# Moving Q rows between the first K pairs in half as many DMA issues, and a constant fill moved from GpSimd to ScalarE

## The chip, the cores and the metric

The kernel runs on one core of a Trainium2 chip. The metric is device time in microseconds for one execution of the whole program, lower is better. Several executions are timed, and one more is taken with the hardware profiler.

## The reference

One layer in three parts, for 16 batches of 64 tokens with 256 features. The change touches only the first part, cross attention of the tokens to a context of 1601 rows per batch, with 16 heads of 16:

```python
q = _qdq(x) @ _qdq(wq).T + bq
kv = cond @ wkv.T + bkv
k, v = jnp.split(kv, 2, axis=-1)
...
attn = jax.nn.softmax(jnp.einsum('bnhd,bmhd->bhnm', q, k) * scale, axis=-1)
o = jnp.einsum('bhnm,bmhd->bnhd', attn, v).reshape(B, N, C)
out = _qdq(o) @ _qdq(wp).T + bp
```

Here x is the layer-normed token tensor and `_qdq` rounds to 8-bit steps by row. A gated delta-rule scan over the tokens and a mixture of 64 experts follow.

## The kernel before

The program is written by hand for each engine: every engine has its own list of instructions, and semaphores (`wait_ge`, `then_inc`) join them. Nothing reorders a list. SP is the engine that issues all DMAs; its list is a queue, so an issue that stands late in it starts late.

**Split numbers.** K and Q are made in f32 and kept as two f16 parts, high and low. A score is the sum of three products (`THIRDS`: high by high, high by low, low by high), laid under each other as three bands of 32 partitions, so that one matmul over 96 rows gives it. The 16 heads are handled as 8 pairs (`PAIRS`); a pair fills 32 rows (`PAIR_ROWS`).

**Moves.** K comes out of the projection in `k_hl[j][part]`, four pairs on 128 partitions for each of the two halves j (`CI` = 2). `move_k(b, j, u)` copies each pair's 32 rows three times into the bands of `kT[u]`: 3 DMAs a pair, 12 for one j, 100 KB each. Q comes out in `c.q_hl[part]` (tile name `v` in the profile, as it lies in the room of v), and `move_q(half)` copies one half of the tokens into `q_rows` in the same way: 3 DMAs for each of 8 pairs, 24 in all, 32 KB each. Half 0 holds batches 0 to 7, half 1 the others. All of these are copies from SBUF to SBUF.

**Two more rows.** `kT` has 98 rows: under the three bands lie two rows (`STACK` to `ROWS_K`) that hold a constant, `SHIFT_TWICE`, by which the softmax's row maximum is subtracted inside the matmul. They are filled once for each of the two buffers, 2 x 6404 elements of f32, L335 and L347.

**Start-up.** SP loads wq, x, wkvT, the biases, the context of batch 0, wp; then, when its f16 parts are made, the context of batch 1 (`reload`), into the same `raw` tile. VectorE quantises wq (`fake_quantise`, L89 to L101), takes the statistics of x (L69 to L74), normalises (L82) and quantises x. ScalarE scales the biases (L417, L418), moves wq's transpose (L420), converts wkv (L424), makes the standard deviation (L426) and converts the context of batch 0 to f16 (L430); GpSimd makes the low parts of that (L289, `ctx_lows`). TensorE projects K, then Q. After that `mask` on GpSimd (L284) multiplies the moved Q with a head mask into `qblk`, for which it waits until all DMAs of half 0 have landed; the scores (L601, with VectorE's maximum L474 behind each) wait for these masks. While GpSimd makes the low parts of batch 1, VectorE quantises wp, and TensorE works through five pairs of scores of batch 0, with the V projections between them (L587).

**The batch loop.** In batch b TensorE makes the second scores (L624), the product with V (L639), and the projection and first scores of what comes next. VectorE converts the context of batch b + 2 (L463), one piece after each pair, so its list waits there for the reload of that context.

Of the kernel before, what the change touches and what calls it, by code (L numbers as in the profile page):

```python
# [8 lines left out]
F32 = mybir.dt.float32  # L9
F16 = mybir.dt.float16  # L10
ACT = mybir.ActivationFunctionType
# [9 lines left out]
CI = DM // P  # L21
PAIRS = HEADS // 2
PAIR_ROWS = 2 * DH
THIRDS = ((0, 0), (0, 1), (1, 0))
# [5 lines left out]
SHIFT_TWICE = struct.unpack("f", struct.pack("I", 0x64006400))[0]  # L30
# [78 lines left out]
def attention(nc, io, c, t, rows_room, weights_room, bank):  # L109
# [11 lines left out]
    STACK = len(THIRDS) * PAIR_ROWS  # L121
    ROWS_K = STACK + 2
    K_MOVES = 16 * len(THIRDS)
    KCH = KROW * P
    with ExitStack() as ctx:
        def sb(name, shape, dt=F32):
            return ctx.enter_context(nc.sbuf_tensor(name, shape, dt))

        def sem(name):
            return ctx.enter_context(nc.semaphore(name))  # L130
# [7 lines left out]
        k_room = [sb(f"kT{u}", [ROWS_K, PAIRS * CTX], F16) for u in range(2)]  # L138
# [5 lines left out]
        q_rows = sb("q_rows", [STACK, PAIRS, TOK], F16)  # L144
# [17 lines left out]
        pool_done, dve_done, consts_ready = sem("q_pool_done"), sem("q_dve_done"), sem("consts_ready")  # L162
# [7 lines left out]
        rows_moved = [sem(f"rows_moved{half}") for half in range(2)]  # L170
# [7 lines left out]
        cleared, rows_cleared, late_cleared = sem("cleared"), sem("rows_cleared"), sem("late_cleared")  # L178
# [36 lines left out]
        @block.sync  # L215
        def _(sp):
            def load(b, j):
                sp.dma_start(raw[:, j, :], io["ctxT"][bass.ds(b, 1), j * P:(j + 1) * P, :]
                             .rearrange("o p m -> p (o m)")).then_inc(ctx_in[j], 16)

            def move_k(b, j, u):

                sp.wait_ge(k_low, b * KGROUPS + (j + 1) * NCH)
                for i in range(PAIRS // CI):
                    for third, (_, part) in enumerate(THIRDS):
                        sp.dma_start(kT[u][third * PAIR_ROWS:(third + 1) * PAIR_ROWS, j * (PAIRS // CI) + i, :],
                                     k_hl[j][part][i * PAIR_ROWS:(i + 1) * PAIR_ROWS, :]
                                     ).then_inc(k_moved[j * (PAIRS // CI) + i], 16)

            def reload(b, j):  # L230

                sp.wait_ge(ctx_low, (b - 1) * KGROUPS + (j + 1) * NCH)
                load(b, j)

            def move_q(half):

                sp.wait_ge(q_low, CI * (half + 1))
                for g in range(PAIRS):
                    j, i = divmod(g, PAIRS // CI)
                    own = slice(512 * half, 512 * half + 512)  # L240
                    for third, (part, _) in enumerate(THIRDS):
                        sp.dma_start(q_rows[third * PAIR_ROWS:(third + 1) * PAIR_ROWS, g, own],
                                     c.q_hl[part][i * PAIR_ROWS:(i + 1) * PAIR_ROWS, j, own]).then_inc(rows_moved[half], 16)

            sp.dma_start(wq, io["wq"].rearrange("(j p) i -> p j i", p=P)).then_inc(wq_in, 16)
            sp.dma_start(x, io["x"].rearrange("b t d -> (b t) d").rearrange("(n p) d -> p n d", p=P)).then_inc(x_in, 16)
            sp.dma_start(t.wkvT, io["wkvT"].rearrange("(j p) o -> p j o", p=P)).then_inc(wkv_in, 16)
            sp.dma_start(c.bk[:, :], io["bkvT"]).then_inc(b_in, 16)
            sp.dma_start(c.bq[:, :], io["bqT"]).then_inc(b_in, 16)
            for j in range(CI):  # L250
                load(0, j)
            sp.dma_start(wp, io["wp"].rearrange("(j p) i -> p j i", p=P)).then_inc(wp_in, 16)
            sp.dma_start(c.bv[:, :], io["bv"].partition_broadcast(P)).then_inc(bp_in, 16)
            sp.dma_start(c.bp[:, :], io["bp"].partition_broadcast(P)).then_inc(bp_in, 16)
            sp.wait_ge(consts_ready, 1)
            for third in range(1, len(THIRDS)):
                sp.dma_start(c.head_mask[third * PAIR_ROWS:(third + 1) * PAIR_ROWS, :], c.head_mask[0:PAIR_ROWS, :]
                             ).then_inc(mask_moved, 16)
            for j in range(CI):
                reload(1, j)  # L260
            move_k(0, 0, 0)
            move_q(0)
            move_k(0, 1, 0)
            move_q(1)
            for j in range(CI):
                reload(2, j)
            for b in range(1, BATCH):
                for j in range(CI):
                    move_k(b, j, b % 2)
                    if b < BATCH - 2:  # L270
                        reload(b + 2, j)
            sp.wait_ge(bp_in, 32)

        @block.gpsimd
        def _(pool):
# [56 lines left out]
                                               pattern=[[8, BATCH]], channel_multiplier=-1))  # L332
            pool.wait_ge(pool_done, last)
            pool.sem_inc(consts_ready, 1)
            pool.memset(k_room[0][STACK:ROWS_K, :].bitcast(F32), SHIFT_TWICE).then_inc(rows_cleared, 1)  # L335
            pool.wait_ge(rows_cleared, 1)
            for n in range(KGROUPS):
                ctx_lows(0, 0, n)
            pool.memset(v[0][:, :, :, DH:V_COLS], 1.0).then_inc(rows_cleared, 1)
            pool.wait_ge(mask_moved, 16 * (len(THIRDS) - 1))  # L340
            pool.wait_ge(rows_moved[0], 16 * len(THIRDS) * PAIRS)
            for q in range(2 * CI):
                mask(0, 0, q, True)
            for n in range(KGROUPS):
# [1 line left out]
            pool.wait_ge(ctx_low, 2 * KGROUPS)  # L346
            pool.memset(k_room[1][STACK:ROWS_K, :].bitcast(F32), SHIFT_TWICE).then_inc(late_cleared, 1)  # L347
            pool.wait_ge(late_cleared, 1)
            pool.wait_ge(rows_moved[1], 16 * len(THIRDS) * PAIRS)
            pool.memset(v[1][:, :, :, DH:V_COLS], 1.0).then_inc(late_cleared, 1)  # L350
            in_batches(batch)

# [1 line left out]
        def _(act):  # L354
# [56 lines left out]
            def q_highs(k):  # L411
                j, cols = q_part(k)
                act.wait_ge(q_ready, k + 1)
                act.activation(c.q_hl[0][:, j, cols], bank[k][:, :], ACT.Identity, bias=bq[:, j:j + 1]).then_inc(q_high, 1)

            act.wait_ge(b_in, 32)
            act.activation(bk[:, :], c.bk[:, :], ACT.Copy, scale=SPLIT).then_inc(b_scaled, 1)  # L417
            act.activation(bq[:, :], c.bq[:, :], ACT.Copy, scale=Q_SPLIT).then_inc(b_scaled, 1)  # L418
# [1646 lines left out]
```

## Time and profile before

| | us |
|---|---|
| median of 3 runs | 1565.47 |
| lowest and highest | 1562.04, 1569.66 |
| profiled execution | 1564.02 |
| its span (first to last instruction) | 1562.3 |
| TensorE busy | 1258.3 (81%) |
| VectorE busy | 1039.6 (67%) |
| ScalarE busy | 658.7 (42%) |
| GpSimd busy | 326.3 (21%) |

The span is what the trace covers; the time of the execution is slightly longer. Engines overlap, so the busy times do not add up to the span. Names in the rows: PE is TensorE, PEld its weight loads, DVE VectorE, ACT ScalarE, POOL GpSimd, SPq SP's queue of DMA issues. All times in the trace are counted from the start of the span.

### The profile page before, as it was taken

The numbers are of one execution on the slowest core, as the hardware profiler recorded it, in microseconds if no ns is written. First come the engines' busy times: TensorE is split into PE (matmuls) and PEld (weight loads), VectorE is DVE, ScalarE is ACT, GpSimd is POOL, SyncE is SP. The second block draws the span as 40 slices with busy tenths as digits, with TensorE's granted clock in tenths as the row PEclk, the third lists the DMA queues.
The fourth block names the chain that finished last, engine by engine and source line by source line (L and its number), as shares of the span: only waits on it lengthen the run. The fifth ranks groups of instructions, "written<-read, shape, count | busy, mean of one in ns | idle before, by whom it ended". The sixth has DMA issues, their size and how long they took to land. (4 is left out here: it accounts for less than half of the span.)

```text
span 1562.3 us, 35879 instructions
## 1 busy us (share of the span) xinstructions
PE 1258.3 (81%) x14310; PEld 838.0 (54%) x14310; DVE 1039.6 (67%) x2129; ACT 658.7 (42%) x1301; POOL 326.3 (21%) x404
## 2 busy tenths in 40 slices
PE   3589999999999999985900656678238999999998
PEld 2367777777777777764400233344134666666664
DVE  8456666666666666638499756766665666666665
ACT  3156666666666666660442300111023444444443
POOL 4322222222222222101039223445100000000000
PEclk9799999999999999997955757999568999999999
DMA  4344444344344433202000000000004333333332
GB/s 150 90 138 107 108 107 107 105 107 105 105 106 105 106 105 96 67 14 55 0 0 0 0 0 1 0 1 1 0 23 126 118 118 118 117 118 116 120 117 86
DMA packets 57010, 119.59 MB, mean 77 GB/s; under 512 B 14192, under 2 KB 27760, under 8 KB 56880
## 3 DMA queue, kind: packets, MB, share of 16 engines
q1 hardware_dynamic: 56880, 117.74, 27.3%
q8 instruction: 96, 1.57, 0.4%
q14 instruction: 34, 0.28, 0.1%
HBM read 74.94 MB, written 1.84 MB: 49 GB/s over the span
## 5 line engine op out<-in xcount | busy, mean ns | idle before, releaser
L474 DVE TENSOR_REDUCE mx<-bank 128x1 f32<-128x384 f32 (+1 forms) x512 | 283.0, 569 | 140.4 <-PE bank L601 139.9
L289 POOL TENSOR_TENSOR ctx<-rows_room,ctx 128x384 f16<-128x384 f32 (+1 forms) x128 | 121.0, 950 | 420.2 <-DVE ctx L463 413.2
L601 PE MATMUL bank<-kT,qblk 96*128 96x384 f16 (+1 forms) x512 | 171.4, 337 | 27.2 <-issue 21.4
L624 PE MATMUL bank<-qblk,kT 98*128 98x128 f16 (+1 forms) x1664 | 177.9, 220 | 9.2 <-ACT weights_room L382 6.8
L624 PEld LDWEIGHTS bank<-qblk,kT 98*128 98x128 f16 (+1 forms) x1664 | 125.4, 99 | 60.0 <-ACT qblk L387 9.6
L382 ACT ACTIVATE rows_room<-bank 128x384 f32<-128x384 f32 (+1 forms) x256 | 131.4, 515 | 38.5 <-PE bank L624 38.1
L382 ACT ACTIVATE weights_room<-bank 128x384 f32<-128x384 f32 (+1 forms) x256 | 129.7, 515 | 36.6 <-PE bank L624 35.7
L587 PE MATMUL bank<-wkvh,ctx 128*128 128x256 f16 (+1 forms) x832 | 144.1, 274 | 0.0
L1820 ACT ACTIVATE hidh<-hid 128x512 f16<-128x512 f32 x96 | 60.4, 629 | 197.9 <-DVE hid L1863 197.9
L468 DVE SCALAR_TENSOR_TENSOR kl<-bank,bk_scaled,kh 128x384 f16<-128x384 f32 (+1 forms) x128 | 80.7, 632 | 75.5 <-ACT kh L364 74.8
L581 PE MATMUL bank<-ctx,wkvh 128*128 128x384 f16 (+1 forms) x512 | 110.0, 337 | 9.0 <-POOL ctx L289 8.6
L1768 PE MATMUL bank<-xTh,wguh 128*128 128x512 f16 x384 | 114.9, 381 | 0.0
L1768 PE MATMUL bank<-xTh,wgul 128*128 128x512 f16 x384 | 114.7, 380 | 0.0
L1768 PE MATMUL bank<-xTl,wguh 128*128 128x512 f16 x384 | 114.7, 380 | 0.0
L1868 DVE TENSOR_TENSOR hidl<-hid,hidh 128x512 f16<-128x512 f32 x96 | 66.5, 693 | 66.8 <-ACT hidh L1820 66.8
L1855 DVE SCALAR_TENSOR_TENSOR upw<-bank,cw 128x512 f32<-128x512 f32 x96 | 66.4, 692 | 63.7 <-PE bank L1768 63.6
L364 ACT ACTIVATE kh<-bank,bk_scaled 128x384 f16<-128x384 f32 (+1 forms) x128 | 76.2, 595 | 74.0 <-PE bank L581 69.8
L1778 PE MATMUL bank<-wdh,hidh 128*128 128x256 f16 x384 | 104.7, 273 | 2.0 <-DVE hidl L1868 2.0
L370 ACT ACTIVATE v<-bank 128x512 f32<-128x512 f32 (+1 forms) x112 | 63.4, 566 | 98.4 <-PE bank L587 98.4
L1778 PE MATMUL bank<-wdl,hidh 128*128 128x256 f16 x384 | 104.7, 273 | 0.0
L1778 PE MATMUL bank<-wdh,hidl 128*128 128x256 f16 x384 | 104.7, 273 | 0.0
L587 PEld LDWEIGHTS bank<-wkvh,ctx 128*128 128x128 f16 (+1 forms) x832 | 82.7, 100 | 14.7 <-issue 0.3
(296 smaller groups left out, 2301.1 us busy)
## 6 DMA issues: line engine op xcount, KB each, us to landing
rows_room<-in_ctxT_dram SPq DMA_DIRECT2D x32, 800.5 KB, 5.1
kT<-kh SPq DMA_DIRECT2D x256, 100.1 KB, 2.5
cw<-cw_rows SPq DMA_DIRECT2D x192, 128.0 KB, 2.5
kT<-kl SPq DMA_DIRECT2D x128, 100.1 KB, 2.4
wgu<-in_guT_dram SPq DMA_DIRECT2D x48, 256.0 KB, 2.7
wd<-in_downT_dram SPq DMA_DIRECT2D x48, 128.0 KB, 2.6
q_rows<-v SPq DMA_DIRECT2D x48, 32.0 KB, 1.8
ctx<-in_x_dram SPq DMA_DIRECT2D x1, 1024.0 KB, 6.6
```

Of the source, the lines that this page charges most:

```text
L289: pool.tensor_tensor(ctx_hl[u][1][:, j, c0:c0 + w], raw[:, j, c0:c0 + w], ctx_hl[u][0][:, j, c0:c0 + w], ALU.subtract).then_inc(ctx_low, 1)
L364: act.activation(k_part(k, 0), prj[:, 0:w], ACT.Identity, bias=bk[:, j:j + 1]).then_inc(k_high, 1)
L382: act.activation(prob[g % 2][:, m0:m0 + w], keyed[n % 2][:, 0:w], ACT.Exp, scale=1.0 / (4 * SPLIT * Q_SPLIT)).then_inc(exp_done, 1)
L468: dve.scalar_tensor_tensor(out=k_part(k, 1), in0=prj_bank(k, u, alone)[:, 0:w], scalar=bk[:, j:j + 1], in1=k_part(k, 0), op0=ALU.add, op1= ...
L474: dve.tensor_reduce(mx[:, h, p, n:n + 1], score[n % 2][:, 0:COLS[n][1]], AX.X, ALU.max).then_inc(mx_done, 1)
L581: ins = pe.matmul(prj[:, 0:w], c.w_hl[a][:, i, j * P:(j + 1) * P], ctx_hl[u][x][:, i, c0:c0 + w], start=(q == 0), stop=(q == len(terms) - 1))
L587: ins = pe.matmul(prj[0:rows, s * DM:(s + 1) * DM], ctx_hl[u][a][:, i, m0:m0 + rows], c.w_hl[x][:, i, DM:2 * DM], start=(q == 0), stop=(q ...
L601: pe.matmul(score[n % 2][:, 0:w], qblk[u][0:STACK, g, :, :].rearrange("p h q -> p (h q)"), kT[u][0:STACK, g, c0:c0 + w], start=True, stop= ...
L624: ins = pe.matmul(keyed[n % 2][0:rows, s * P:(s + 1) * P], kT[u][:, g, m0:m0 + rows], qblk[u][:, g, :, :].rearrange("p h q -> p (h q)"), s ...
L1768: ins = pe.matmul(dst[:, :], wgu_hl[u][a][:, i, g, :], x_hl[b][:, i, cols], start=(k == 0), stop=(k == len(terms) - 1))
L1778: ins = pe.matmul(acc[n // 2][:, (n % 2) * DM:(n % 2 + 1) * DM], hid_hl[h][a][:, k * P:(k + 1) * P], wd_hl[u][b][:, :], start=False, stop= ...
L1868: dve.tensor_tensor(hid_hl[h][1][:, :], hid[h][:, :], hid_hl[h][0][:, :], ALU.subtract).then_inc(hid_low, 1)
```

## The change

On SP, Q's DMAs are formed over both halves j at once: one DMA takes pair i and pair i + 4, as two blocks in each row, so that a half is moved in 12 DMAs of 64 KB. They stand after the first two of K's pairs, not after the first four. GpSimd's fill of the two constant rows of `kT[0]` is left out; ScalarE makes it, ahead of everything else it does, as a scaled copy of a tile of ones. The waits for `rows_moved` count the new number of DMAs. The fill of `kT[1]` stays on GpSimd.

```diff
--- before.py
+++ after.py
@@ -218,10 +218,10 @@
                 sp.dma_start(raw[:, j, :], io["ctxT"][bass.ds(b, 1), j * P:(j + 1) * P, :]
                              .rearrange("o p m -> p (o m)")).then_inc(ctx_in[j], 16)
 
-            def move_k(b, j, u):
+            def move_k(b, j, u, pairs=range(PAIRS // CI)):
 
                 sp.wait_ge(k_low, b * KGROUPS + (j + 1) * NCH)
-                for i in range(PAIRS // CI):
+                for i in pairs:
                     for third, (_, part) in enumerate(THIRDS):
                         sp.dma_start(kT[u][third * PAIR_ROWS:(third + 1) * PAIR_ROWS, j * (PAIRS // CI) + i, :],
                                      k_hl[j][part][i * PAIR_ROWS:(i + 1) * PAIR_ROWS, :]
@@ -232,15 +232,14 @@
                 sp.wait_ge(ctx_low, (b - 1) * KGROUPS + (j + 1) * NCH)
                 load(b, j)
 
-            def move_q(half):
+            def move_q(sp, half):
 
                 sp.wait_ge(q_low, CI * (half + 1))
-                for g in range(PAIRS):
-                    j, i = divmod(g, PAIRS // CI)
-                    own = slice(512 * half, 512 * half + 512)
+                own = slice(512 * half, 512 * half + 512)
+                for i in range(PAIRS // CI):
                     for third, (part, _) in enumerate(THIRDS):
-                        sp.dma_start(q_rows[third * PAIR_ROWS:(third + 1) * PAIR_ROWS, g, own],
-                                     c.q_hl[part][i * PAIR_ROWS:(i + 1) * PAIR_ROWS, j, own]).then_inc(rows_moved[half], 16)
+                        sp.dma_start(q_rows[third * PAIR_ROWS:(third + 1) * PAIR_ROWS, i::PAIRS // CI, own],
+                                     c.q_hl[part][i * PAIR_ROWS:(i + 1) * PAIR_ROWS, :, own]).then_inc(rows_moved[half], 16)
 
             sp.dma_start(wq, io["wq"].rearrange("(j p) i -> p j i", p=P)).then_inc(wq_in, 16)
             sp.dma_start(x, io["x"].rearrange("b t d -> (b t) d").rearrange("(n p) d -> p n d", p=P)).then_inc(x_in, 16)
@@ -258,10 +257,11 @@
                              ).then_inc(mask_moved, 16)
             for j in range(CI):
                 reload(1, j)
-            move_k(0, 0, 0)
-            move_q(0)
+            move_k(0, 0, 0, range(0, 2))
+            move_q(sp, 0)
+            move_k(0, 0, 0, range(2, PAIRS // CI))
             move_k(0, 1, 0)
-            move_q(1)
+            move_q(sp, 1)
             for j in range(CI):
                 reload(2, j)
             for b in range(1, BATCH):
@@ -332,13 +332,11 @@
                                                pattern=[[8, BATCH]], channel_multiplier=-1))
             pool.wait_ge(pool_done, last)
             pool.sem_inc(consts_ready, 1)
-            pool.memset(k_room[0][STACK:ROWS_K, :].bitcast(F32), SHIFT_TWICE).then_inc(rows_cleared, 1)
-            pool.wait_ge(rows_cleared, 1)
             for n in range(KGROUPS):
                 ctx_lows(0, 0, n)
             pool.memset(v[0][:, :, :, DH:V_COLS], 1.0).then_inc(rows_cleared, 1)
             pool.wait_ge(mask_moved, 16 * (len(THIRDS) - 1))
-            pool.wait_ge(rows_moved[0], 16 * len(THIRDS) * PAIRS)
+            pool.wait_ge(rows_moved[0], 16 * len(THIRDS) * (PAIRS // CI))
             for q in range(2 * CI):
                 mask(0, 0, q, True)
             for n in range(KGROUPS):
@@ -346,7 +344,7 @@
             pool.wait_ge(ctx_low, 2 * KGROUPS)
             pool.memset(k_room[1][STACK:ROWS_K, :].bitcast(F32), SHIFT_TWICE).then_inc(late_cleared, 1)
             pool.wait_ge(late_cleared, 1)
-            pool.wait_ge(rows_moved[1], 16 * len(THIRDS) * PAIRS)
+            pool.wait_ge(rows_moved[1], 16 * len(THIRDS) * (PAIRS // CI))
             pool.memset(v[1][:, :, :, DH:V_COLS], 1.0).then_inc(late_cleared, 1)
             in_batches(batch)
 
@@ -413,6 +411,10 @@
                 act.wait_ge(q_ready, k + 1)
                 act.activation(c.q_hl[0][:, j, cols], bank[k][:, :], ACT.Identity, bias=bq[:, j:j + 1]).then_inc(q_high, 1)
 
+            act.wait_ge(consts_ready, 1)
+            room = k_room[0][STACK:ROWS_K, :].bitcast(F32)
+            act.activation(room, c.ones[STACK:ROWS_K, 0:1].broadcast_to([ROWS_K - STACK, room.shape[-1]]), ACT.Copy,
+                           scale=SHIFT_TWICE).then_inc(rows_cleared, 1)
             act.wait_ge(b_in, 32)
             act.activation(bk[:, :], c.bk[:, :], ACT.Copy, scale=SPLIT).then_inc(b_scaled, 1)
             act.activation(bq[:, :], c.bq[:, :], ACT.Copy, scale=Q_SPLIT).then_inc(b_scaled, 1)
```

On SP, from the first K move to the first Q move, before (the source tile of Q is called v):

```order
L226 DMA kT<-kh 32x1601
L226 DMA kT<-kl 32x1601
L226 DMA kT<-kh 32x1601 x2
L226 DMA kT<-kl 32x1601
L226 DMA kT<-kh 32x1601 x2
L226 DMA kT<-kl 32x1601
L226 DMA kT<-kh 32x1601 x2
L226 DMA kT<-kl 32x1601
L226 DMA kT<-kh 32x1601
L242 DMA q_rows<-v 32x512 x24
```

and now:

```order
L226 DMA kT<-kh 32x1601
L226 DMA kT<-kl 32x1601
L226 DMA kT<-kh 32x1601 x2
L226 DMA kT<-kl 32x1601
L226 DMA kT<-kh 32x1601
L241 DMA q_rows<-v 32x2x512 x12
L226 DMA kT<-kh 32x1601
```

Six K issues have moved behind Q, and 24 issues of 32 x 512 have become 12 of 32 x 2 x 512. The second Q move stands where it did, behind the last K pair, also with 12 issues.

On ScalarE, from its start, before:

```order
L417 ACT_TABLE_LOAD
L417 ACTIVATE bk_scaled<-bk 128x2
L418 ACTIVATE bq_scaled<-bq 128x2
L420 ACTIVATE wqT<-bank 128x512
L424 ACTIVATE wkvh<-v 128x512 x2
L426 ACT_TABLE_LOAD
L426 ACTIVATE std<-var 128x8
```

and now:

```order
L416 ACT_TABLE_LOAD
L416 ACTIVATE kT<-ones 2x6404
L419 ACTIVATE bk_scaled<-bk 128x2
L420 ACTIVATE bq_scaled<-bq 128x2
L422 ACTIVATE wqT<-bank 128x512
L426 ACTIVATE wkvh<-v 128x512 x2
L428 ACT_TABLE_LOAD
L428 ACTIVATE std<-var 128x8
```

The fill is new at the head of the list; no table load is added. On GpSimd the row `MEMSET kT 2x6404` ahead of the first low parts is gone, and nothing else has moved there.

## Rows read from the trace of the kernel before

**Rows 1.** Windows: busy us (x instructions) by engine, TensorE's granted clock, DMA.
```profile
core 0: us, PE busy (x) PEld busy (x) DVE busy (x) ACT busy (x) POOL busy (x), PEclk, DMA share, GB/s
62.00:64.00 2.00, 2.00 (x11) 1.30 (x10) 1.02 (x2) 0.00 (x0) 2.00 (x4) 0.50 0.68 154
90.00:91.00 1.00, 1.00 (x4) 0.34 (x3) 0.61 (x2) 0.00 (x0) 0.82 (x2) 0.50 0.03 13
310.00:600.00 290.00, 282.79 (x5169) 212.19 (x5167) 194.53 (x411) 179.56 (x369) 73.06 (x89) 1.00 0.40 104
```

**Rows 2.** Timeline around the first scores: start, us, operation, [idle before <-releaser].
```profile
38.42 0.75 DVE L519 SCALAR_TENSOR_TENSOR v<-bank,bq_scaled,v 128x512 f16<-128x512 f32 x1 [0.33 <-ACT v L414]
...
51.82 0.62 DVE L101 TENSOR_SCALAR rows_room<-rows_room,qs 128x256 f32<-128x256 f32 x2
...
60.98 2.32 POOL L284 TENSOR_TENSOR qblk<-q_rows,head_mask 96x256 f16<-96x256 f16 x4 [36.73 <-DMA q_rows<-v]
...
61.69 0.80 PE L601 MATMUL bank<-kT,qblk 96*128 96x384 f16 x2 [16.00 <-issue]
...
64.84 0.65 PE L601 MATMUL bank<-kT,qblk 96*128 96x384 f16 x2
```

**Rows 3.** Timeline of SP's queue; rows of one kind in a row are merged.
```profile
1.30 0.46 SPq L246 DMA_DIRECT2D ctx<-in_x_dram  x1
1.80 0.58 SPq L247 DMA_DIRECT2D v<-in_wkvT_dram  x1
...
36.87 0.51 SPq L226 DMA_DIRECT2D kT<-kh  x1
...
44.42 15.17 SPq L242 DMA_DIRECT2D q_rows<-v  x24
...
67.28 16.55 SPq L242 DMA_DIRECT2D q_rows<-v  x24
83.87 1.06 SPq L218 DMA_DIRECT2D rows_room<-in_ctxT_dram  x2
```

**Rows 4.** Timeline of VectorE and TensorE in the first batch.
```profile
88.33 0.36 DVE L463 CAST ctx<-rows_room 128x384 f16<-128x384 f32 x1 [3.25 <-DMA rows_room<-in_ctxT_dram]
...
89.22 0.50 PE L601 MATMUL bank<-kT,qblk 96*128 96x384 f16 x1 [2.47 <-DVE mx L474]
...
92.49 0.33 PE L624 MATMUL bank<-qblk,kT 98*128 98x128 f16 x3
```

**Rows 5.** Timeline of GpSimd, VectorE and ScalarE in the start-up.
```profile
3.70 5.43 POOL L335 MEMSET kT<- 2x6404 f32 x1 [0.15 <-POOL batch_mask L330]
...
4.53 4.63 DVE L91 TENSOR_SCALAR qs<-amax 128x2 f32<-128x2 f32 x1
...
9.64 0.20 ACT L417 ACTIVATE bk_scaled<-bk 128x2 f32<-128x2 f32 x1 [7.56 <-DMA bq<-in_bqT_dram]
...
11.04 2.70 DVE L69 BATCH_NORM_STATS2 stat<-ctx 128x6 f32<-128x256 f32 x8
...
12.39 0.60 ACT L420 ACTIVATE wqT<-bank 128x512 f32<-128x512 f32 x1 [2.44 <-PE bank L675]
...
14.45 0.17 DVE L74 TENSOR_SCALAR var<-mv 128x8 f32<-128x8 f32 x1
...
15.33 0.21 ACT L426 ACTIVATE std<-var 128x8 f32<-128x8 f32 x1
```

**Rows 6.** One line's instructions (L82): durations ns, first and last start us.
```profile
L82 DVE TENSOR_SCALAR rows_room<-rows_room,mv,rstd x16: 407/409/411, 728.3 to 1149.4; 128x256 f32<-128x256 f32 x16
L82 DVE TENSOR_SCALAR rows_room<-ctx,mv,rstd x8: 949/1000/1121, 16.2 to 22.7; 128x256 f32<-128x256 f32 x8
```

**Rows 7.** Groups by form, ScalarE: busy us, mean ns, then idle before.
```profile
L1161 ACT ACTIVATE co<-co 128x5120 f32<-128x5120 f32 x1 | 4.5, 4470 | 4.9 <-DVE co L1106 4.9
```

**Rows 8.** DMA issues, 0 to 62 us: KB each, us from issue to landing.
```profile
ctx<-in_x_dram SPq DMA_DIRECT2D x1, 1024.0 KB, 6.6
...
v<-in_wkvT_dram SPq DMA_DIRECT2D x1, 512.0 KB, 7.5
```

**Rows 9.** The page's groups: busy us, mean ns of one, idle before and releaser.
```profile
L474 DVE TENSOR_REDUCE mx<-bank 128x1 f32<-128x384 f32 (+1 forms) x512 | 283.0, 569 | 140.4 <-PE bank L601 139.9
```

## The prediction, made before the changed kernel was run

> **What bounds the kernel now.** I read the windows first. In the batch loop (310 to 600 us) TensorE is busy 282.8 of 290 us at a granted clock of 1.00 [rows 1], so in the long middle of the program only TensorE work would buy time, and this change has none. It acts on what lies ahead of that loop. What matters is whether the first batches start earlier, and whether what starts earlier meets a new wait.
>
> The timeline around the first scores answers the first question. TensorE sits idle for 16.0 us ahead of its first score matmul at 61.69, GpSimd has waited 36.7 us for q_rows when its first mask runs at 60.98, and VectorE finished its last work (wp's quantisation) at 51.82 + 0.62 = 52.44 [rows 2]. So from 52.4 on nothing but the moved queries is waited for. The issue queue says why they are late: SP works without a pause from 36.87, first 12 issues of K (36.87 to 44.42, 0.629 us each), then 24 issues of Q (15.17 us, 0.632 each), and the masks start 2.0 us after the last of these began (44.42 + 23 x 0.632 = 58.96) [rows 2, 3]. The gap is one of issue time, not of bytes.
>
> There is a second, smaller hole. The second half of Q takes 16.55 us of SP from 67.28, and only then is the context of batch 2 loaded (83.87). VectorE waits 3.25 us for it until 88.33; TensorE stands for 2.47 us until 89.22 and then works for 3.27 us, up to 92.49; in the middle of that stretch its granted clock is 0.50 (1.2 GHz) [rows 1, 3, 4].
>
> **Part 1: the fill of the moved-key rows goes from GpSimd to ScalarE.** On GpSimd it ran from 3.70 to 9.13. VectorE's 2-element L91 began at 4.53 and took 4.63 us, until 9.16, 0.03 us after the fill ended: it was held by it [rows 5]. Another row shows the same thing: L82 takes 409 ns alone and 949 to 1121 ns (median 1000) beside GpSimd's eight context subtractions, at the same place in the start-up [rows 6]. Without the fill L91 ends some 4.4 us earlier, and so does wq's quantisation.
>
> ScalarE: the fill is one ACTIVATE of 6404 f32 per row, starting at about 3.7. Nearest row: 5120 elements in 4.47 us [rows 7], so in proportion 5.6 us, ending at 9.3. ScalarE had been waiting for the biases until 9.64 in any case [rows 5], so the cover is 5.9 us long and the fill costs nothing; each us beyond that is lost in full. It then idled 2.44 us for TensorE's transposed wq until 12.39. With the transposes 4.4 us earlier that idle time goes, and nothing else moves into it: std would come 2.44 us earlier, at 12.89. Is its input there? x lands at 1.30 + 6.6 = 7.9, the statistics take 14.62 - 11.04 = 3.6 us, so 11.5, in time for the table load ahead of std; wkvT lands at 1.80 + 7.5 = 9.3, before 10.4, where its conversion is then due [rows 3, 5, 8]. So **2.44 us**, and I take it that the VectorE and GpSimd work behind it, which keeps its order, passes the shift on to the first K move: 34.43.
>
> **Part 2: SP's queue.** Ahead of the masks there now stand 6 K issues and 12 Q issues instead of 12 and 24: 3.77 + 7.58 = 11.36 us instead of 22.72, a saving of **11.36 us**. The Q issues now carry 64 KB in two blocks per row. I price one at the old 0.632: the nearest rows for several blocks in a row are the load of x, 1024 KB in eight blocks per partition, issued in 0.46 us, so size does not set the issue time [rows 3]; from above the bound is twice 0.632. The landing, 2.0 us for 32 KB, grows by an estimated 0.15 for the 32 KB more, since x with 1024 KB lands in 6.6 [rows 8]. Are the operands ready? The second low part of Q ends at 38.42 + 0.75 = 39.17, less 2.44 = 36.7; Q's turn is at 34.43 + 3.77 = 38.2 [rows 2]. So the masks start at 60.98 - 2.44 - 11.36 = 47.2 and the first scores at 47.9.
>
> The moved-back K issues: pairs 2 and 3 are issued by 49.6 and land some 2 us later, while TensorE still has pair 0; pairs 4 to 7 follow until 57.1. Their operands stand ahead of wp's quantisation in VectorE's order, whose last row would start at 49.4 [rows 2]. No wait is added there.
>
> **What takes the place of the gap.** VectorE is now the later one: wp's quantisation would end at 52.44 - 2.44 = 50.0 if left alone, but the masks start at 47.2 and the context subtractions of batch 1 follow at 49.5. Six of VectorE's tensor_scalars (L91, L96 twice, L98, L101 twice) fall in that stretch, and by [rows 5, 6] each is held by the GpSimd instruction it meets: a mask is 2.32/4 = 0.58 us [rows 2], a subtraction about 0.95. One for each GpSimd instruction from 47.9 on gives three masks and three subtractions, 3 x 0.58 + 3 x 0.95 = 4.6, so 52.5. The first maximum (0.57 us [rows 9]) is then done at 53.1, and TensorE's second pair of scores, which needs it, starts there instead of at 64.84 - 13.80 = 51.0. That gives back **2.1 us**, so the first gap is worth 11.7.
> The Trainium skill, SBUF — State Buffer, Who interferes with whom, says the same in sharper form: VectorE and GpSimd share one port pair as an exclusive lock, held for a whole instruction, and whoever issued first makes the other wait. With it in mind a GpSimd instruction may as well be the one that waits; then VectorE would end at 50.0 and the 2.1 would stay a gain. L91 and L82 show the side on which VectorE waits.
>
> **The second hole.** SP reaches the reload at 34.43 + 24 x 0.629 + 12 x 0.632 + 12 x 0.690 (16.55/24) = 65.4 and the data is there 88.33 - 83.87 = 4.46 later, at 69.9. VectorE asks for it at 85.08 - 11.7 = 73.4 [rows 3, 4]. The wait is gone with 3.5 us to spare, and with it TensorE's 2.47 us and half of its 3.27 us at half clock: **4.1 us**. The reload also waits for GpSimd's subtractions of batch 1; these end near 49.5 + 8 x 0.95 = 57.1. After that the loop is TensorE's, and an earlier start is handed on to the end.
>
> **Sum**: 2.44 + 11.36 - 2.1 + 4.1 = 15.8 us. The profiled execution took 1564.0 (span 1562.3), which becomes 1548.2 (span 1546.5). It lies 1.4 under the median of the runs, 1565.5, so on the median the forecast is 1549.6. The three runs lie 7.6 us apart, about 0.5%, which is what a measurement of this kernel can tell from no change.
>
> **Rivals.**
> 1. No hold on wp's quantisation (GpSimd waits, or the operations slip between). For it: the clash lasts less than 3 us. Against it: L91 and all eight L82. Gain 17.9, time 1547.6. Chance 0.17.
> 2. Only part arrives. The clock: TensorE now stands again from about 50.5 to 53.1, and in its first V group it ran at 0.50 (62 to 64 us) [rows 1]; if this lasts for one V group of 2.6 us more, 1.3 to 2 us go. The fill: at 1.0 us per 1000 elements it is 6.4 us, 0.5 over its cover; at 11 us it takes all of the 2.44 and 2.7 more. Or the margin of 3.5 us at the reload is used up and the 4.1 stays lost. Any one gives 1551 to 1555. Chance 0.14.
> 3. The bigger issue costs double (1.26 us each, as if SP paid by block). The masks gain only 59.59 - 53.3 = 6.3, and the reload goes to 81.1, landing at 85.6 where VectorE asks at 78.8: a wait of 6.8 for the old 3.25. Net gain 2.7, time 1562.8, within the noise. Chance 0.05.
> 4. The other sign, by the same mechanism: with t us for one Q issue the net is 21.4 - 12t on the masks and 12.95 - 13.1t at the reload, 34.3 - 25.1t in all. It turns negative at t = 1.37 and passes 0.5% of loss at 1.68 (at 1.7, 1574). For it: SP's issues do differ by kind (0.46 for x, 0.63 for Q). Against it: x with eight times as many blocks is the cheap one. Chance 0.04.
> 5. The change does not do what it says: L91 stays long because something else held it. Its end 0.03 us behind the fill's speaks against that, and it would cost 2.4 us of the 15.8, within the range. SP's order is written out, so that part cannot be undone.
>
> **How the numbers follow.** The likeliest case (0.60) is 1549.6, which I call 1549.5. Its own bounds are 1547.6 (no hold) and about 1552 (a slower clock, a slower landing, a fill of 6.4), and 3 us of noise on a median at either side. The range 1543.5 to 1556.5 takes in rivals 1 and 2. Faster by over 0.5% (below 1557.7): 0.60 + 0.17 + 0.12 = 0.89, less 0.01 for what I have not seen: 0.88. Within 0.5%: 0.05 + 0.02 + 0.01 = 0.08. Slower: 0.04.
>
> **What would show it.** In the changed kernel's timeline: L91 at about 0.17 us near 4.5; the ScalarE fill of 2 x 6404 in 5 to 6 us and over before the bias scaling; std at 12.9; the first K move at 34.4; 12 Q issues in 7.6 us; masks at 47.2; wp's last quantisation ending at 52 to 53 with tensor_scalars of 0.6 to 1 us among them; no wait of VectorE for the context of batch 2; TensorE's first batch complete some 16 us earlier and the same distance kept at 600 us. The forecast is wrong if a Q issue takes over 1 us, if the fill takes over 8 us, or if the distance won by 100 us is lost by 600.

## The result and the profile after

| | before | after |
|---|---|---|
| median of 10 runs, us | 1565.6 | 1561.4 |
| lowest and highest | 1562.0, 1573.8 | 1557.4, 1564.2 |
| ratio, 95% interval | | 0.9962 [0.9947, 0.9977] |
| span of the profiled execution | 1562.3 | 1558.3 |

Faster by 0.38%, which is some 6 us (4.2 between the two medians), where 16 us and a median of 1549.5 were forecast. It lies outside the range of 1543.5 to 1556.5.

The trace shows that most of the rows that I had forecast are there, on time or early. First ScalarE, start to std, with VectorE's L91 (start us, us, operation, [idle before <-releaser]):

```profile
3.62 5.53 ACT L416 ACTIVATE kT<-ones 2x6404 f32<-2x6404 f32 x1 [1.54 <-POOLq L334]
4.29 0.17 DVE L91 TENSOR_SCALAR qs<-amax 128x2 f32<-128x2 f32 x1
...
9.18 0.20 ACT L419 ACTIVATE bk_scaled<-bk 128x2 f32<-128x2 f32 x1
...
9.39 0.58 ACT L422 ACTIVATE wqT<-bank 128x512 f32<-128x512 f32 x1
...
12.31 0.21 ACT L428 ACTIVATE std<-var 128x8 f32<-128x8 f32 x1
```

The fill takes 5.53 us (5.6 forecast), ends ahead of the biases' old turn, L91 takes 0.17 us, and std comes 3.02 us before its row in [rows 5]. Then SP's queue:

```profile
31.73 0.51 SPq L226 DMA_DIRECT2D kT<-kh  x1
...
35.47 7.70 SPq L241 DMA_DIRECT2D q_rows<-v  x12
...
54.69 7.68 SPq L241 DMA_DIRECT2D q_rows<-v  x12
62.41 2.54 SPq L218 DMA_DIRECT2D rows_room<-in_ctxT_dram  x2
```

The first K move is 5.14 us earlier than in [rows 3], and twelve bigger issues take 0.64 us each. The masks follow at 44.74, 16.2 us earlier than in [rows 2]. And here is what that met, on VectorE and GpSimd:

```profile
44.80 1.15 DVE L91 TENSOR_SCALAR qs<-amax 128x2 f32<-128x2 f32 x1
...
46.19 6.36 DVE L96 TENSOR_SCALAR rows_room<-rows_room,qr 128x256 f32<-128x256 f32 x1
52.47 0.99 DVE L96 TENSOR_SCALAR rows_room<-rows_room,qr 128x256 f32<-128x256 f32 x1
53.49 1.14 DVE L98 TENSOR_SCALAR rows_room<-rows_room 128x512 f32<-128x512 f32 x1
54.67 5.74 DVE L101 TENSOR_SCALAR rows_room<-rows_room,qs 128x256 f32<-128x256 f32 x2
60.34 2.29 DVE L476 TENSOR_REDUCE mx<-bank 128x1 f32<-128x384 f32 x4
...
44.74 2.32 POOL L284 TENSOR_TENSOR qblk<-q_rows,head_mask 96x256 f16<-96x256 f16 x4 [23.70 <-DMA q_rows<-v]
47.03 7.32 POOL L289 TENSOR_TENSOR ctx<-rows_room,ctx 128x384 f16<-128x384 f32 x8
54.41 5.60 POOL L345 MEMSET kT<- 2x6404 f32 x1
```

Read the two columns of times against each other. wp's quantisation needs about 2.1 us of tensor_scalars when alone. It now begins with the masks and ends at 60.4. One L96 takes 6.36 us: it meets the third mask, and GpSimd starts seven more instructions before it gets in. The L101 pair begins 0.26 us after GpSimd's second fill and ends at 60.41, 0.4 us behind it; its first instruction takes 5.49 us of that. The first maximum is at 60.34, and TensorE shows what that costs:

```profile
45.45 0.80 PE L603 MATMUL bank<-kT,qblk 96*128 96x384 f16 x2 [5.26 <-issue]
...
60.94 1.02 PE L603 MATMUL bank<-kT,qblk 96*128 96x384 f16 x2 [12.12 <-DVE mx L476]
...
76.40 0.33 PE L626 MATMUL bank<-qblk,kT 98*128 98x128 f16 x3
...
85.35 0.33 PE L626 MATMUL bank<-qblk,kT 98*128 98x128 f16 x3
```

The idle time of 16.0 us ahead of the first scores has become 5.26, and a new one of 12.12 us stands behind them. The last row, 85.35, answers to 92.49 in [rows 4]: 7.1 us earlier, of which 3.0 had been won when the batch loop began (76.40, before 79.36) and 4.2 because the hole at the reload is gone, as forecast.

### The profile page after: what moved, and what is told of

Its sections match the earlier page's. It is cut to its first block and busy times, and to the rows that moved or that the text cites. A ratio compares the mean times of both kernels' runs of the same rounds, so it can differ in the third digit from the quotient of the medians.

```text
span 1558.3 us, 35854 instructions
## 1 busy us (share of the span) xinstructions
PE 1260.1 (81%) x14310; PEld 837.1 (54%) x14310; DVE 1047.6 (67%) x2129; ACT 664.1 (43%) x1302; POOL 321.1 (21%) x403
## 5 line engine op out<-in xcount | busy, mean ns | idle before, releaser
L1822 ACT ACTIVATE hidh<-hid 128x512 f16<-128x512 f32 x96 | 60.4, 629 | 197.8 <-DVE hid L1865 197.8
```

## The experiments

All ratios are to the kernel before, run on the same chip beside each; "last copy" is the trace's start of the last batch's output copy on ScalarE, the last event of the attention loop (698.35 before, 692.68 after). The ratio is of several executions, the two times are of one, so they need not agree.

| run | ratio, 95% interval | first maximum | last copy |
|---|---|---|---|
| changed kernel | 0.9962 [0.9947, 0.9977] | 60.34 | 692.68 |
| fill only | 0.9967 [0.9950, 0.9985] | 57.66 | 695.91 |
| queue only | 0.9992 [0.9980, 1.0003] | 64.86 | 698.78 |
| K first | 0.9910 [0.9890, 0.9930] | 49.83 | 684.82 |
| GpSimd waits | 0.9914 [0.9893, 0.9936] | 48.00 | 680.93 |
| second fill on ScalarE | 0.9931 [0.9914, 0.9949] | 55.20 | 687.95 |
| waits and second fill | 0.9886 [0.9866, 0.9905] | 48.46 | 680.40 |
| wp first | 0.9910 [0.9894, 0.9927] | 53.55 | 686.00 |
| waits, 24 issues | 0.9988 [0.9974, 1.0002] | 53.80 | 697.98 |
| gaps on GpSimd | 0.9907 [0.9878, 0.9937] | 51.34 | 684.82 |

**Fill only.** The kernel before with this alone:

```diff
-            pool.memset(k_room[0][STACK:ROWS_K, :].bitcast(F32), SHIFT_TWICE).then_inc(rows_cleared, 1)
-            pool.wait_ge(rows_cleared, 1)
...
+            act.wait_ge(consts_ready, 1)
+            room = k_room[0][STACK:ROWS_K, :].bitcast(F32)
+            act.activation(room, c.ones[STACK:ROWS_K, 0:1].broadcast_to([ROWS_K - STACK, room.shape[-1]]), ACT.Copy,
+                           scale=SHIFT_TWICE).then_inc(rows_cleared, 1)
```

> The kernel before with the first fill moved to ScalarE and nothing else. Theory H (the queue's gain is eaten because GpSimd's instructions from the first mask on hold VectorE's wp quantisation): the first K move comes 5.1 us earlier, as in the changed kernel (31.7 for 36.9), masks at about 55.8, first maximum at 57.1, the hole at the reload of batch 2 stays; median about 5.1 under before, 1560.5, so as good as the whole change. Rival Q (the queue part carries the gain and the fill is worth its predicted 2.4): about 1563.

Ratio 0.9967, 5.2 us, where the whole change gives 0.9962: the two intervals overlap for the most part. First maximum 4.55 us earlier than before, wp's quantisation ending alone at 48.5, long before the masks at 56.4. The hole stays and is somewhat longer (VectorE waits 4.3 us for the context), so that only 2.4 us are left in this trace at the last copy. Rival Q's 1563 and H's 1560.5 lie both within the interval (2.3 to 7.8 us of gain); the trace's first K move (4.6 us earlier) speaks for H.

**Queue only.** The changed kernel with that edit undone, so Q's move alone.

> The changed kernel with the first fill back on GpSimd: only Q's DMAs are halved and moved. Theory H: masks at about 49.6, just as wp's quantisation begins; its tensor_scalars are held through the context subtractions and the second fill, first maximum near 65, later than before (62.2); the hole at the reload is gone (-4.1); net -1 us, about 1564.5. Rival Q: 11.4 - 2.1 + 4.1 = 13.4 gained, 1552.

```profile
50.68 7.30 DVE L96 TENSOR_SCALAR rows_room<-rows_room,qr 128x256 f32<-128x256 f32 x2
58.02 1.14 DVE L98 TENSOR_SCALAR rows_room<-rows_room 128x512 f32<-128x512 f32 x1
59.19 5.75 DVE L101 TENSOR_SCALAR rows_room<-rows_room,qs 128x256 f32<-128x256 f32 x2
64.86 2.29 DVE L474 TENSOR_REDUCE mx<-bank 128x1 f32<-128x384 f32 x4
```

VectorE's timeline shows the same pattern of 7.3, 1.1 and 5.7 us. Masks 11.7 us earlier than before, first maximum 2.7 us later; time 0.9992, no change that can be told. This rules out 1552, rival Q.

**K first.** The changed kernel with Q behind all four pairs again:

```diff
-            move_k(0, 0, 0, range(0, 2))
-            move_q(sp, 0)
-            move_k(0, 0, 0, range(2, PAIRS // CI))
+            move_k(0, 0, 0)
+            move_q(sp, 0)
```

> The changed kernel with Q's first move put back behind all four K pairs of half 0 (still 12 issues). Masks come 3.8 us later, at 48.5. Theory H: wp's quantisation then runs alone from 44.1 and ends at 46.9 with tensor_scalars of 0.17 to 0.43 us, first maximum at about 49.5 instead of 60.3; about 11 us faster than the changed kernel, 1550.5. Rival Q (the queue decides): masks later, so slower, about 1565.

```profile
45.23 0.62 DVE L96 TENSOR_SCALAR rows_room<-rows_room,qr 128x256 f32<-128x256 f32 x2
45.88 0.43 DVE L98 TENSOR_SCALAR rows_room<-rows_room 128x512 f32<-128x512 f32 x1
46.35 0.62 DVE L101 TENSOR_SCALAR rows_room<-rows_room,qs 128x256 f32<-128x256 f32 x2
49.83 1.02 DVE L475 TENSOR_REDUCE mx<-bank 128x1 f32<-128x384 f32 x2 [2.86 <-PE bank L602]
```

Masks 3.9 us later (48.60), and the program faster: 0.9910, last copy 7.9 us ahead of the changed kernel. One part of the change, undone, more than doubles its gain. Later masks let the quantisation through: L101 ends at 46.97, ahead of them.

**GpSimd waits.** The changed kernel with one line:

```diff
             for q in range(2 * CI):
                 mask(0, 0, q, True)
+            pool.wait_ge(wp_quant, CI)
             for n in range(KGROUPS):
                 ctx_lows(1, 1, n)
```

> The changed kernel with one wait more: after its four masks GpSimd waits until wp is quantised before it makes the low parts of batch 1. Theory H: VectorE is held by the masks alone, wp done at 47.5 to 48.5, first maximum at 48.5 instead of 60.3, about 12 us faster than the changed kernel, 1549.5. Rival Q or a rival in which the scores wait for DMA: no gain, 1561, or slower since GpSimd's later fill now ends later.

```profile
44.80 0.57 DVE L91 TENSOR_SCALAR qs<-amax 128x2 f32<-128x2 f32 x1
...
45.60 1.08 DVE L96 TENSOR_SCALAR rows_room<-rows_room,qr 128x256 f32<-128x256 f32 x2
46.72 0.72 DVE L98 TENSOR_SCALAR rows_room<-rows_room 128x512 f32<-128x512 f32 x1
47.47 0.62 DVE L101 TENSOR_SCALAR rows_room<-rows_room,qs 128x256 f32<-128x256 f32 x2
48.00 2.29 DVE L477 TENSOR_REDUCE mx<-bank 128x1 f32<-128x384 f32 x4
```

With everything else in place the first maximum comes 12.3 us earlier than in the changed kernel and the last copy 11.8 us. GpSimd stands for 1.02 us. The ratio is 0.9914, some 7.5 us better than the changed kernel's; the profiled execution is 17.4 us ahead of before at the last copy and lost 12.6 of that behind the attention (below).

**Second fill on ScalarE.** The changed kernel, with the other fill also moved:

```diff
-            pool.memset(k_room[1][STACK:ROWS_K, :].bitcast(F32), SHIFT_TWICE).then_inc(late_cleared, 1)
...
             for k in range(CI, 2 * CI):
                 q_highs(k)
+            late = k_room[1][STACK:ROWS_K, :].bitcast(F32)
+            act.activation(late, c.ones[STACK:ROWS_K, 0:1].broadcast_to([ROWS_K - STACK, late.shape[-1]]), ACT.Copy,
+                           scale=SHIFT_TWICE).then_inc(late_cleared, 1)
```

> The changed kernel with the second fill (the constant rows of the other K buffer) on ScalarE too, behind its last Q part, where ScalarE idles from 41 to 48.9. Theory H: the last two tensor_scalars of wp, held 5.7 us by that fill on GpSimd, are short now; the first one held for the context subtractions stays held; wp done near 55 instead of 60.4, first maximum 55.3; 5 us faster than the changed kernel, a ratio to before near 0.993. Rival S (the subtractions alone do the harm, and whatever follows them takes the place of the fill): no gain over the changed kernel, 0.996.

```profile
46.18 7.28 DVE L96 TENSOR_SCALAR rows_room<-rows_room,qr 128x256 f32<-128x256 f32 x2
53.49 1.14 DVE L98 TENSOR_SCALAR rows_room<-rows_room 128x512 f32<-128x512 f32 x1
54.67 0.62 DVE L101 TENSOR_SCALAR rows_room<-rows_room,qs 128x256 f32<-128x256 f32 x2
55.20 2.29 DVE L478 TENSOR_REDUCE mx<-bank 128x1 f32<-128x384 f32 x4
```

L101 falls from 5.74 to 0.62 us and nothing else in these rows moves: the fill was worth 5.1 us at the first maximum and 4.7 at the last copy. Rival S, by which nothing would be gained over the changed kernel, is out by the trace; the two ratios' intervals just touch.

**Waits and second fill.** Both edits together.

> Both: GpSimd waits for wp's quantisation, and the second fill is on ScalarE. Theory H: nothing of VectorE's chain is under that fill any more in the run with the wait alone, so the same as that run, first maximum at 48.0, last batch's copy at 680.9 within 0.5 us, ratio 0.991. Rival S2 (the fill also slows the first five pairs of scores): 1 to 3 us better, 0.989 to 0.990.

0.9886, 17.9 us faster than before and the lowest ratio here, though its interval overlaps those of the other runs near 0.991. The last copy is 0.5 us ahead of the run with the wait alone, but everything here began 0.46 us later (masks 45.19 for 44.73), so 1.0 us is gained between them. The run with the wait alone (first two rows) and this one show where:

```profile
55.47 5.43 POOL L346 MEMSET kT<- 2x6404 f32 x1
59.79 1.14 DVE L485 TENSOR_SCALAR shift<-row_max 128x4 f16<-128x4 f32 x1
...
59.79 0.17 DVE L487 TENSOR_SCALAR shift<-row_max 128x4 f16<-128x4 f32 x1
```

One more tensor_scalar of VectorE, the shift after the fifth pair's maxima, met the fill and was held to its end at 60.90. So theory H was wrong that nothing of VectorE's chain lay under it, and S2 was wrong that the scores were slowed: the maxima beside the fill take the same time in both runs.

**wp first.** VectorE quantises wp ahead of its eight casts:

```diff
-            for n in range(KGROUPS):
-                ctx_highs(1, 1, n, 2)
             dve.wait_ge(wp_in, 16)
             fake_quantise(dve, t, wp, wp, CI, done, wp_quant)
+            for n in range(KGROUPS):
+                ctx_highs(1, 1, n, 2)
```

> The changed kernel with VectorE quantising wp ahead of its conversion of batch 1's context instead of after it. Theory H: the quantisation runs alone from 41.9 to 44.8; the casts then meet only GpSimd's four masks, since GpSimd's subtractions wait for the casts; first maximum at 48 to 50, ratio 0.991 to 0.992. Rival L (any two-port work of VectorE beside GpSimd is held as long as the quantisation was, the casts too): first maximum later than 55, 0.994 or more.

```profile
44.09 0.62 DVE L101 TENSOR_SCALAR rows_room<-rows_room,qs 128x256 f32<-128x256 f32 x2
...
44.89 1.34 DVE L465 CAST ctx<-rows_room 128x384 f16<-128x384 f32 x1
46.16 1.34 DVE L465 CAST ctx<-rows_room 128x384 f16<-128x384 f32 x1
47.42 1.97 DVE L465 CAST ctx<-rows_room 128x449 f16<-128x449 f32 x1
49.30 2.06 DVE L465 CAST ctx<-rows_room 128x384 f16<-128x384 f32 x1
```

The quantisation ran alone, as said. But the casts did not meet the masks only: GpSimd subtracts as soon as the first pieces are there, and a cast that takes 0.35 us alone takes up to 2.06. The four shown were each held for two GpSimd instructions, two later ones for one. First maximum 53.55, between the two theories' numbers; ratio 0.9910. I had left out that the casts feed what holds them.

**Waits, 24 issues.** The run with the wait, `move_q` and its waits as before the change: the halving alone undone.

> The run with GpSimd's wait, but with Q again in 24 issues of 32 KB per half: the halving alone undone. Theory H and rival Q agree on the issue times: masks 7.6 us later, at 52.3, first scores at 53.0, so the first gap is 4.9 us longer than with 12 issues (48.1 to 53.5 for the first maximum); the reload of batch 2 is reached 15.2 us later, at 77.6, and lands at 82 where VectorE asks at about 76: the hole is back. 5.4 + 5 to 8 us slower than the run with the wait, ratio 0.997 to 1.0.

```profile
84.81 0.36 DVE L467 CAST ctx<-rows_room 128x384 f16<-128x384 f32 x1 [8.13 <-DMA rows_room<-in_ctxT_dram]
```

The first maximum is 5.8 us later than with 12 issues, and VectorE waits 8.1 us for the context of batch 2, which SP reaches at 80.3. At the start of the batch loop 6.7 us are lost against the run with the wait, at the last copy 17.0: some 10 us of it come at the reload, more than I gave it, since a batch that starts earlier asks for its context earlier. By the two ratios the halving is worth less, 0.74% or 11.6 us, as the run with the wait lost time behind the attention.

**Gaps on GpSimd.** GpSimd waits for its own last instruction after each mask and each subtraction:

```diff
                 mask(0, 0, q, True)
+                pool.wait_ge(q_masked, q + 1)
             for n in range(KGROUPS):
                 ctx_lows(1, 1, n)
+                pool.wait_ge(ctx_low, KGROUPS + n + 1)
```

> The changed kernel with GpSimd waiting for its own last instruction after each of the four masks and eight subtractions of batch 1, so that its instructions no longer follow each other without a gap; each then costs about 0.1 us more. Theory G (a held tensor_scalar misses its turn when GpSimd's next instruction is already queued behind the running one): now each of the six passes at the next boundary, wp done near 50, well ahead of the fill, first maximum at 50 to 51, ratio 0.991 to 0.992. Rival W (the hold of 6.4 us over seven instructions has nothing to do with gaps): first maximum at 60, ratio 0.996 or above.

```profile
46.33 0.55 DVE L91 TENSOR_SCALAR qs<-amax 128x2 f32<-128x2 f32 x1
...
47.12 1.27 DVE L96 TENSOR_SCALAR rows_room<-rows_room,qr 128x256 f32<-128x256 f32 x2
48.42 1.09 DVE L98 TENSOR_SCALAR rows_room<-rows_room 128x512 f32<-128x512 f32 x1
49.55 1.87 DVE L101 TENSOR_SCALAR rows_room<-rows_room,qs 128x256 f32<-128x256 f32 x2
51.34 2.28 DVE L477 TENSOR_REDUCE mx<-bank 128x1 f32<-128x384 f32 x4
```

Now each of the six is held for one GpSimd instruction at most, just what the prediction had assumed. The masks begin 0.7 us later than in the changed kernel (45.46) and the first maximum comes 9.0 us earlier. The four masks take 2.78 us instead of 2.32 and the eight subtractions 8.17 instead of 7.32, and the program is 0.55% faster for it.

## Why the prediction was wrong, step by step

**The step that failed** is "One for each GpSimd instruction from 47.9 on gives three masks and three subtractions, 3 x 0.58 + 3 x 0.95 = 4.6, so 52.5". The mechanism was named and its place was right; the hold, which gave the sum its term of 2.1 us, was mis-sized. From L91's start to L101's end the quantisation took 15.6 us, where I had some 4.6. L82 in [rows 6] was held for one GpSimd instruction each time, and I took that for a rule; L96 was held for eight (6.36 us). That pushed the last two against GpSimd's second fill, which I had not put in the sum at all though it follows the subtractions in GpSimd's list: 5.1 us more, by the run that moved it. Those two make up nearly all of it: L91 took 1.15 us, the second L96 0.99 and L98 1.14, much as priced. In place of the "2.1 us" given back stand 12.3: TensorE's second pair of scores starts at 60.94, where the masks' 16.2 us taken from 64.84 in [rows 2] would have given 48.6. The run with GpSimd's wait says the same, with its first maximum at 48.00 for 60.34. Against before the first maximum gained 1.9 us (62.21 before), the second pair 3.9, of which 3.0 were left at the batch loop.

In the run with gaps each of the six ends 0.02 us (2 elements per row), 0.15 (256) or 0.28 (512) behind the end of the GpSimd instruction that it met. The 6.36 us of the changed kernel end in the same way, 0.15 us behind a GpSimd instruction, but behind the eighth and not the first. The Trainium skill, SBUF — State Buffer, A bandwidth-pool intuition that's wrong, tells of a DMA issued by GpSimd that a VectorE copy blocked until the copy's end and some 115 ns more. Here it is VectorE that is blocked: the run with gaps agrees with one such wait per instruction, the 6.36 us do not, and there the measurement decides.

None of the three signs that the prediction names as proof against it came: a Q issue took 0.64 us, the fill 5.53, and some 6 us were still won at 600 us. What the forecast had listed and the trace denies is wp's last quantisation at 52 to 53 (60.41) with tensor_scalars of 0.6 to 1 us (6.36 and 5.49).

**Fill, 2.44 us**: too low. L91 took 0.17 us, so rival 5 is out. std came 3.02 us earlier, since the biases were there by the fill's end, and their scaling began at 9.18 instead of 9.64. The first K move came 5.14 earlier. Of the other 2.1 us, 1.1 came where VectorE normalises x: its L82 began 3.4 us earlier than in [rows 6] and took 6.96 us in all instead of 7.62, as the first of the eight now starts ahead of GpSimd's subtractions and takes 0.41 us. The rest is TensorE's clock. x's transposes, 16 matmuls:

```profile
26.45 2.27 PE L687 MATMUL bank<-ident,rows_room 128*128 128x128 f32 x16 [1.52 <-DVE rows_room L101]
```

They came after only 1.52 us of idle time instead of 3.80, at a granted clock of 1.00; before, the clock was 0.50 by the second half of them, and they took 3.39 us.

**Queue, 11.36 us**: right. 16.24 us for the masks, of which 5.14 is the start-up and 11.1 the queue. One issue of 64 KB costs 0.64 us, which settles rivals 3 and 4 (no doubling). No engine shows a wait for the K pairs moved back.

**Second hole, 4.1 us**: right, 4.2 measured, but it is not independent of the first gap, as the run with 24 issues shows.

**"An earlier start is handed on to the end"**: mostly. Of 7.1 us at 85 us, 5.7 were left at the last copy and 4.0 at the end of the span. The largest loss is in the first stage after the attention, over the same sixteen matmuls, in the changed kernel and then in the kernel before:

```profile
729.02 9.37 PE L926 MATMUL bank<-rows_room,weights_room 128*128 128x512 f32 x16 [0.78 <-PEq L731]
...
735.40 7.10 PE L924 MATMUL bank<-rows_room,weights_room 128*128 128x512 f32 x16 [0.89 <-PEq L729]
```

The mean granted clock over these rows is 0.76 in the changed kernel, where it was still 0.50 for the first 2 us, and 1.00 in the kernel before. Of the ten traces of the table above, eight lose 2.2 to 2.5 us here; queue only and gaps do not. Fill only, without the queue's part, has the loss, and gaps, with the whole change, has not, so it does not come with the change as such; what decides it stays open.

Further on the executions differ by more. From ScalarE's copy at 887.39 in before to the one at 1207.74 the kernel before and the changed kernel both took 320.4 us, the run with the wait 330.2, with the same instructions, and that run's executions spread over 11 us.

**The range** had this outcome out because "2.1 back" had no upper bound of its own. The six instructions could have been bounded by the whole of GpSimd's list up to its next wait: masks, subtractions and fill, in the times measured 2.3 + 7.3 + 5.6 us from 44.74, ending at 60.0. That is what happened, to 0.4 us.

## What to carry to other kernels

When an engine is woken earlier, write down its whole list up to its next wait, and what the engines that share something with it have yet to do in that stretch; the work that used to run beside an idle GpSimd is the first to look at. Price a stall of VectorE beside GpSimd by the length of GpSimd's unbroken run of instructions, not by one of them; that was the bound that held in these runs. A wait that makes GpSimd start a little later, or lets it pause, can be worth ten times what it costs (1.0 us for 11.8 at the last copy here). And price a halved queue at every place that stands behind it, the next load too.

## What the runs showed of the hardware

- VectorE's tensor_scalars and casts in SBUF, reading f32 and of 2 to 512 elements per row, were held by GpSimd's instructions, a fill of two rows included (5.49 us); its maxima from PSUM were not (0.54 to 0.62 us with the fill beside them), nor was the reciprocal of 2 elements (0.17 us beside a mask). For how many GpSimd instructions varies: one (L82, some casts, and all six with gaps), two (L91 and the other casts), eight (L96). With GpSimd waiting between its instructions it was never more than one. Why the unbroken run let L82 in each time and L96 not stays open.
- When VectorE does get in, GpSimd's subtraction takes 0.95 to 0.96 us for 0.91: the price is nearly all on VectorE's side.
- A ScalarE fill of 2 x 6404 f32 from one broadcast column takes 5.53 us, GpSimd's 5.43, and no VectorE work beside it is stretched (L91 0.17 us for 4.63).
- An issue from SBUF to SBUF costs SP 0.63 us for 32 KB and 0.64 for 64 KB in two blocks per row.
